# Hidden column tiles from the fourth on one place earlier in the order of three engines

## The chip, the core and the metric

The kernel runs on one core of one Trainium2 chip. The metric is the device time of the whole program in microseconds (us); the time of a kernel is the median of several runs. The engines of the core run side by side, each with its own program in a fixed order, and wait for one another by semaphores: PE is TensorE (matmuls), ACT is ScalarE, DVE is VectorE, POOL is GpSimd, and SP is SyncE, which issues the DMAs here.

## What is computed

128 rows of 64 tokens with 256 features go through four residual layers. Each row picks its own weights by an id.

```python
x = x + lora_B[lang] @ (lora_A[lang] @ x) + lang_embed[lang]        # layer 0
hid = relu(wi @ x + 2 * common_lora_wi(x) + 2 * expert_lora_wi(x))  # layer 1, 1024 hidden columns
x = x + wo @ hid + 2 * common_lora_wo(hid) + 2 * expert_lora_wo(hid)
x = x + weight[expert] @ x + bias[expert]                           # layer 2
z = relu(down_w[profile] @ x + down_b[profile])                     # layer 3
x = x + layernorm(x + up_w[profile] @ z + up_b[profile]) * ln_g[profile] + ln_b[profile]
```

## The kernel before

The rows are sorted by expert and cut into 16 blocks of 8 rows, 512 tokens each. Every product is made of three matmuls on split operands (high part of the weight with high part of the data, low with high, high with low), so each tile that leaves PSUM is evicted twice: ACT writes the high part, then DVE subtracts it and writes the low part.

The order is written out by hand. `step(n, ...)` exists once for each engine, and step n runs three things woven together: the main part of block n (layer 1), the tail of block n-1 (layers 2 and 3, in two halves of four rows) and the front of block n+1 (layer 0 and the expert LoRA's first factor). Step 0 has no tail, step 15 no front, and a last tail follows it. There are no priorities: what an engine does next is what its own `step` says next.

The pieces of PE's program that the text names:
- `hidden(n, par, m)`, called **h m**: hidden column tile m of 8, six matmuls of 512 columns (L532, L533, L537 with `w_wi`) and one with the expert factor (L600), into one of two PSUM banks, `h_bank[m % 2]`. It waits until tile m-2 has been evicted by DVE.
- `outputs(n, par, m)`, called **out m**: eight matmuls (L619 twice, then L532, L533, L537 twice with `w_wo`) that use tile m. It waits for both evictions of tile m and counts `h_used` up.
- `x3_of` (L694), called **x3-0** and **x3-1** for the two halves: layer 2. `x3t` (L704): four transposes of its result, **x3t-0** and **x3t-1**. `z_of` (L718), **z-0** and **z-1**: layer 3 down. `zt` (L726): transposes. `y_of` (L671, L672, L675), **y-0** and **y-1**: layer 3 up. `x2_cols` (L660): the last term of layer 1 for the block before.
- `t0` (w_small), `x1_cols` (L643) and `t1` (L655): the front of the next block.

PE's order in a middle step is: base of h0, out7 of the block before, rest of h0, h1, x2_cols, h2, out0, x3-0, out1, h3, x3t-0, out2, z-0, h4, zt-0, out3, y-0, x3-1, h5, out4, x3t-1, t0, h6, z-1, out5, zt-1, x1_cols, h7, y-1, out6, t1.

Eviction m on ACT (`h`, L912) writes into `hp[:, m % 2]`, the buffer that out m-2 reads. It therefore waits for two things:

```python
            def h(n, m):
                if m >= 2 or not first_block(n):
                    act.wait_ge(h_used, 8 * n + m - 1)
                act.wait_ge(h_psum, 8 * n + m + 1)
```

DVE's part of it (L1218) waits for ACT's. On ACT the same queue holds the tail's evictions: `x3_lo` (two copies into x3lo after x3-0 or x3-1, L886), `x3t` (x3p after the transposes), `z_` (t2f after z), `zt` (zpad, L966, which y needs). On DVE it holds the adds that make the rows of x3 (L1263, L1268, L1269; the first needs the bias rows that SP loads, and PE's transposes wait for the last), then the low parts of x3p (L1273) and zpad (L1297), two adds of the down bias (L1291, L1293), the sum x1 (L1337), `normalize` (L1322, which waits for POOL's rstd) and `x1lo` (L1343), the low part of the next block's x1, for which t1 on PE waits.

Of the kernel before, what the change touches and what calls it, by code (L numbers as in the profile page):

```python
# [73 lines left out]
def build(nc, x_rows, lang, expert, profile, lang_emb, common_small, common_wi_bT, common_wo_a,  # L74
          weights, sub_b, down_b, prof_adds, prof_g, out):
    ctx = ExitStack()
    with ctx:
# [451 lines left out]
        def _(pe):  # L529
# [232 lines left out]
            def step(n, par, main, tail, front):  # L762
                blk_t, blk_f = n - 1, n + 1
                if not main:
                    first_front()
                    return
                hidden_base(n, par, 0)
                if tail:
                    outputs(blk_t, 1 - par, KF - 1)
                hidden_expert(n, par, 0)  # L770
                if first_block(n):
                    pe.wait_ge(factor_split, 4)
                    common(6)
                hidden(n, par, 1)
                if tail:
                    x2_cols(blk_t, 1 - par)
                hidden(n, par, 2)
                if first_block(n):
                    pe.wait_ge(common_added, 3)
                outputs(n, par, 0)  # L780
                if tail:
                    if first_block(blk_t):
                        wait_split(pe)
                    if isinstance(n, int) and n == 3:
                        pe.wait_ge(masks_made, 2)
                    pe.wait_ge(x1_full, 2 * n + 2)
                    pe.wait_ge(t1_masked, n + 1)
                    x3_of(blk_t, 0, experts_of(blk_t, 0))
                outputs(n, par, 1)
                hidden(n, par, 3)  # L790
                if tail:
                    pe.wait_ge(y_rows, 2 * blk_t)
                    x3t(blk_t, 0)
                outputs(n, par, 2)
                if tail:
                    ps = z_of(blk_t, 0)
                hidden(n, par, 4)
                if tail:
                    es = experts_of(blk_t, 1)
                    zt(blk_t, 0)  # L800
                outputs(n, par, 3)
                if tail:
                    y_of(blk_t, 0, ps)
                    x3_of(blk_t, 1, es)
                hidden(n, par, 5)
                outputs(n, par, 4)
                if tail:
                    pe.wait_ge(y_rows, 2 * blk_t + 1)
                    x3t(blk_t, 1)
                if front:  # L810
                    t0(blk_f, 1 - par)
                hidden(n, par, 6)
                if tail:
                    ps = z_of(blk_t, 1)
                outputs(n, par, 5)
                if tail:
                    if front:
                        pe.wait_ge(t0_masked, blk_f + 1)
                    zt(blk_t, 1)
                if front:  # L820
                    x1_cols(blk_f)
                hidden(n, par, 7)
                if isinstance(n, int) and n == 3:
                    pe.wait_ge(x1_full, 2 * blk_f + 2)
                    embeddings(2, list_bank[1], ROWS - FIRST)
                if tail:
                    y_of(blk_t, 1, ps)
                if front:
                    outputs(n, par, 6)
                    t1(blk_f, 1 - par)  # L830
                if isinstance(n, int) and n == 2:
                    listing(2, list_bank[1], ROWS - FIRST)
                if isinstance(n, int) and n == 3:
                    pe.wait_ge(emb_made, 2)
                    pe.wait_ge(ids_made, 2)
# [48 lines left out]
        def _(act):  # L884
# [19 lines left out]
            def late(m):  # L904
                for c in LATE_HI[m]:
                    split_hi(c)
# [103 lines left out]
            def step(n, par, main, tail, front):  # L1010
                blk_t, blk_f = n - 1, n + 1
                if not main:
                    first_front()
                    return
                if tail:
                    t2(blk_t)
                h(n, 0)
                h(n, 1)
                if tail:
                    x2(blk_t, 1 - par, 0)  # L1020
                if front:
                    act.wait_ge(h_psum, 8 * n)
                    x_hi(blk_f, 1 - par)
                h(n, 2)
                if tail:
                    x3_lo(blk_t, 0)
                h(n, 3)
                if tail:
                    x3t(blk_t, 0)
                    x2(blk_t, 1 - par, 1)  # L1030
                    z_(blk_t, 0)
                h(n, 4)
                if first_block(n):
                    late(4)
                if tail:
                    zt(blk_t, 0)
                    x3_lo(blk_t, 1)
                h(n, 5)
                if first_block(n):
                    late(5)  # L1040
                if tail:
                    x3t(blk_t, 1)
                if front:
                    act.wait_ge(x1_psum, 2 * blk_f)
                    t0(blk_f)
                h(n, 6)
                if tail:
                    z_(blk_t, 1)
                    zt(blk_t, 1)
                if front:  # L1050
                    x1_hi_of(blk_f, 1 - par)
                if first_block(n):
                    late(6)
                h(n, 7)
                if isinstance(n, int) and n == 3:
                    row_columns(2, list_bank[1], FIRST, ROWS - FIRST)
                if front:
                    act.wait_ge(h_psum, 8 * n + 8)
                    t1(blk_f)
                if first_block(n):  # L1060
                    late(7)
# [18 lines left out]
        def _(dve):  # L1080
# [306 lines left out]
            def step(n, par, main, tail, front):  # L1387
                blk_t, blk_f = n - 1, n + 1
                if not main:
                    first_front()  # L1390
                    return
                if tail:
                    t2(blk_t)
                h(n, 0)
                h(n, 1)
                if tail:
                    x2(blk_t, 1 - par)
                    x2lo(blk_t, 1 - par, 0)
                h(n, 2)
                if tail:  # L1400
                    x3_(blk_t, 0)
                h(n, 3)
                if tail:
                    x3t(blk_t, 0)
                    x2lo(blk_t, 1 - par, 1)
                    z_(blk_t, 0)
                    zt_bias(blk_t, 0)
                h(n, 4)
                if first_block(n):
                    late(4)  # L1410
                if tail:
                    zt(blk_t, 0)
                    y_(blk_t, 0)
                    stat(blk_t, 0)
                    x3_(blk_t, 1)
                h(n, 5)
                if first_block(n):
                    late(5)
                if tail:
                    dve.wait_ge(y_stats, 2 * blk_t + 1)  # L1420
                    x3t(blk_t, 1)
                    aggregate(0)
                if front:
                    dve.wait_ge(t1_lo, blk_f)
                    t0(blk_f)
                    t0lo(blk_f)
                h(n, 6)
                if tail:
                    z_(blk_t, 1)
                    zt_bias(blk_t, 1)  # L1430
                if front:

                    if tail:
                        dve.wait_ge(x2_lo, 2 * blk_t + 2)
                    x1_sum(blk_f, 1 - par)
                if tail:
                    zt(blk_t, 1)
                    normalize(blk_t, 0)
                if front:
                    x1lo(blk_f, 1 - par)  # L1440
                h(n, 7)
                if front:
                    t1(blk_f)
                if tail:
                    y_(blk_t, 1)
                    stat(blk_t, 1)
                    dve.wait_ge(y_stats, 2 * blk_t + 2)
                if front:
                    t1lo(blk_f)
                if tail:  # L1450
                    aggregate(1)
                if isinstance(n, int) and n == 2:
                    place_rest()
                if tail and front:
                    normalize(blk_t, 1)
                if isinstance(n, int) and n == 2:
                    make_masks(2, list_bank[1], FIRST, ROWS - FIRST)
# [246 lines left out]
```

## Time and profile before

| | us |
|---|---|
| median of 3 runs | 905.87 |
| lowest and highest | 905.17, 906.5 |
| the profiled execution, its own time | 908.61 |
| its span, first to last instruction | 906.9 |
| PE, DVE, POOL, ACT busy | 745.7, 525.9, 351.6, 268.3 |

The profile is one execution. Matmuls overlap: a matmul of 512 columns is recorded with about 0.39 us, but the next starts 0.23 us after it. Where the text speaks of how long a piece of PE's program lasts, it counts from its first start to the next piece's first start. A time in brackets behind a row is idle time of that engine ahead of the row, with what ended it; on PE it counts from the end of the last matmul and so is some 0.16 us less than the delay of the start. "Granted clock" is the share of TensorE's full speed: 1.00 is 2.4 GHz and 0.50 is 1.2 GHz.

### The profile page before, as it was taken

How to read it: one execution, taken by the hardware profiler on the slowest of the kernel's cores; microseconds unless marked ns; L12 is line 12 of the kernel's file. 1: busy time of each engine (PE TensorE's matmuls, PEld its weight loads, DVE VectorE, ACT ScalarE, POOL GpSimd, SP SyncE). 2: the span in 40 equal slices, each digit the busy share in tenths (PEclk: the TensorE clock that was granted, in tenths of full speed). 3: DMA queues.
4: the chain of work that ended last, by engine and by line, in shares of the span. 5: the costliest groups of instructions: out<-in, count | busy, mean ns of one | idle time of the engine just before them, and what ended most of it. 6: DMA issues, size and time to landing. Idle time of an engine off the chain costs nothing.

```text
span 906.9 us, 14406 instructions
## 1 busy us (share of the span) xinstructions
PE 745.7 (82%) x3616; PEld 601.3 (66%) x3617; DVE 525.9 (58%) x974; ACT 268.3 (30%) x488; POOL 351.6 (39%) x421
## 2 busy tenths in 40 slices
PE   1269695775998989899998989989989989899963
PEld 1158584664786767677776767777767767677852
DVE  6248454446665665657475664657475656556655
ACT  4134331321333332233323232323323332323320
POOL 2204767565334242334334242334343343423243
PEclk9679897887999999899999999999999999999976
DMA  7565410511515152251515152342515251523231
GB/s 214 194 164 170 110 40 20 132 47 42 129 46 133 49 116 83 76 122 47 132 41 135 39 125 71 81 115 52 136 41 132 51 133 48 129 67 85 56 105 23
DMA packets 108926, 84.60 MB, mean 93 GB/s; under 512 B 54604, under 2 KB 95832, under 8 KB 108760
## 3 DMA queue, kind: packets, MB, share of 16 engines
q1 hardware_dynamic: 108888, 84.15, 36.1%
q8 instruction: 17, 0.28, 0.1%
q14 instruction: 21, 0.17, 0.1%
HBM read 71.77 MB, written 12.32 MB: 93 GB/s over the span
## 4 chain that ended last, share of the span: by engine, by line
SPq 40%; issue 20%; POOL 13%; PE 11%; DVE 7%; DMA 6%; ACT 2%; POOLq 0%; DVEq 0%; ACTq 0%
SPq L421 17%; SPq L456 6%; SPq L414 6%; SPq L349 4%; SPq L396 4%; DMA adds<-in_prof_adds 3%; POOL y L1595 2%; SPq L410 2%; POOL x L1599 2%; POOL y L1611 2%; POOL tree L1533 2%; PE bank L532 2%; PE bank L537 2%; PE bank L533 2%; POOL rstd L1605 1%
## 5 line engine op out<-in xcount | busy, mean ns | idle before, releaser
L1595 POOL TENSOR_TENSOR y<-x,adds 128x512 f32<-128x512 f32 x31 | 39.9, 1286 | 217.4 <-DMA adds<-in_prof_adds 165.2
L1218 DVE SCALAR_TENSOR_TENSOR hp<-bank,hp 128x512 fp32r<-128x512 f32 x128 | 86.6, 686 | 58.3 <-ACT hp L912 56.8
L532 PE MATMUL bank<-x1p,w_wi 128*128 128x512 f32 x256 | 105.9, 414 | 0.0
L537 PE MATMUL bank<-x1p,w_wi 128*128 128x512 f32 x256 | 104.7, 409 | 0.0
L532 PE MATMUL bank<-hp,w_wo 128*128 128x512 f32 x256 | 104.6, 409 | 0.0
L533 PE MATMUL bank<-x1p,w_wi 128*128 128x512 f32 x256 | 104.5, 408 | 0.0
L533 PE MATMUL bank<-hp,w_wo 128*128 128x512 f32 x256 | 103.9, 406 | 0.0
L537 PE MATMUL bank<-hp,w_wo 128*128 128x512 f32 x256 | 103.5, 404 | 0.0
L912 ACT ACTIVATE hp<-bank 128x512 fp32r<-128x512 f32 x128 | 74.2, 590 | 63.0 <-PE bank L600 58.4
L619 PE MATMUL bank<-hp,w_a 128*128 128x512 f32 x252 | 87.1, 429 | 4.4 <-DVE hp L1218 3.8
L1573 POOL TENSOR_TENSOR x1p<-x_in,x1p 128x1024 fp32r<-128x1024 f32 x15 | 36.1, 2404 | 119.5 <-ACT x1p L886 119.5
L1611 POOL TENSOR_TENSOR y<-y,gains 128x512 f32<-128x512 f32 x31 | 41.5, 1337 | 94.8 <-DVE y L1322 92.4
L694 PE MATMUL bank<-w_sub,x2p 128*128 x496 | 65.3, 285 | 4.0 <-DVE x2p L1249 4.0
L1263 DVE TENSOR_TENSOR x3lo<-x3lo,sub_bias 128x512 f32<-128x512 f32 x31 | 28.6, 921 | 67.4 <-DMA sub_bias<-in_sub_b 46.9
L694 PEld LDWEIGHTS bank<-w_sub,x2p 128*128 128x128 f32 x496 | 63.2, 192 | 5.9 <-issue 4.4
L704 PE MATMUL bank<-ident,x 128*128 128x128 f32 x128 | 23.7, 315 | 50.6 <-DVE x L1269 50.2
L532 PEld LDWEIGHTS bank<-x1p,w_wi 128*128 128x128 f32 x256 | 50.4, 197 | 13.1 <-DVE hp L1218 3.9
L532 PEld LDWEIGHTS bank<-hp,w_wo 128*128 128x128 f32 x256 | 50.9, 199 | 11.8
L533 PEld LDWEIGHTS bank<-hp,w_wo 128*128 128x128 f32 x256 | 50.6, 198 | 11.8
L886 ACT ACTIVATE x3lo<-bank 64x512 f32<-64x512 f32 x62 | 36.7, 593 | 72.9 <-PE bank L694 72.3
L537 PEld LDWEIGHTS bank<-hp,w_wo 128*128 128x128 f32 x256 | 50.4, 197 | 11.8
L537 PEld LDWEIGHTS bank<-x1p,w_wi 128*128 128x128 f32 x256 | 50.5, 197 | 11.5
(232 smaller groups left out, 1475.0 us busy)
## 6 DMA issues: line engine op xcount, KB each, us to landing
adds<-in_prof_adds SPq DMA_DIRECT2D x124, 128.0 KB, 2.9
w_a<-a_tables SPq DMA_DIRECT2D x32, 320.0 KB, 3.9
w_b<-b_tables SPq DMA_DIRECT2D x128, 80.0 KB, 3.5
x_in<-in_x_rows SPq DMA_DIRECT2D x128, 64.0 KB, 1.9
out_rows<-y SPq DMA_DIRECT2D x128, 64.0 KB, 2.0
sub_bias<-in_sub_b SPq DMA_DIRECT2D x124, 64.0 KB, 2.7
gains<-in_prof_g SPq DMA_DIRECT2D x124, 64.0 KB, 2.5
y<-in_weights SPq DMA_DIRECT2D x5, 512.0 KB, 3.7
```

Of the source, the lines that this page charges most:

```text
L414: sp.dma_start(f32(w_b[p0:p0 + RANK, par, :]), b_tables[part, bass.ds(e * RANK, RANK), :]).then_inc(w_landed, 16)
L421: sp.dma_start(dst[q, r // 2, :], row.partition_broadcast(SEQ)).then_inc(landed, 16)
L456: sp.dma_start(out[bass.ds(rows[r] * SEQ, SEQ), :], y[q, half, (r // 2) * D:(r // 2 + 1) * D]).then_inc(out_stored[half], 16)
L532: nc.tensor.matmul(bank, w(0), x(0), start=first, stop=False)
L533: nc.tensor.matmul(bank, w(1), x(0), start=False, stop=False)
L537: return nc.tensor.matmul(bank, w(0), x(1), start=False, stop=last)
L619: last = nc.tensor.matmul(t2_bank[:, :], tile_a(par, m), hid(part), start=m == 0 and part == 0, stop=m == KF - 1 and part == 1)
L694: last = nc.tensor.matmul(bank_of[half][odd][:, t * D:(t + 1) * D], both, w_sub[:, part, bass.ds(es[r] * D + k * EXPERTS * D, D)], start=k ...
L912: nc.scalar.activation(hp[:, m % 2, 0, :], h_bank[m % 2][:, :], ACT.Relu).then_inc(h_hi, 1)
L1218: V.scalar_tensor_tensor(out=hp[:, m % 2, 1, :], in0=h_bank[m % 2][:, :], scalar=0.0, in1=f32(hp[:, m % 2, 0, :]), op0=ALU.max, op1=ALU.su ...
L1595: G.tensor_tensor(y[:, half, :].rearrange("p (t c) -> p t c", c=D), x3v, bases_of[own][:, :, 0:D], ALU.add).then_inc(y_base, 1)
L1611: G.tensor_tensor(y[:, half, :], y[:, half, :], gains[:, :, :].rearrange("p t c -> p (t c)"), ALU.mult).then_inc(y_gained, 1)
```

## The change

No instruction is added, taken away or resized. On PE, h3 moves from behind out1 to ahead of x3-0, h4 to behind out1, h5 to where h4 stood, h6 to where h5 stood, and h7 from behind x1_cols to behind z-1; out5 moves ahead of z-1, and out6 ahead of y-1. The new order from h2 on is: h2, out0, h3, x3-0, out1, h4, x3t-0, out2, z-0, h5, zt-0, out3, y-0, x3-1, h6, out4, x3t-1, t0, out5, z-1, h7, zt-1, x1_cols, out6, y-1, t1.

On ACT and DVE each eviction from the fourth on moves likewise. The lines that say so, cut to the calls that change place:

```diff
                 outputs(n, par, 0)
+                hidden(n, par, 3)
                 if tail:
...
                     x3_of(blk_t, 0, experts_of(blk_t, 0))
                 outputs(n, par, 1)
-                hidden(n, par, 3)
+                hidden(n, par, 4)
...
-                hidden(n, par, 4)
+                hidden(n, par, 5)
...
-                hidden(n, par, 5)
+                hidden(n, par, 6)
                 outputs(n, par, 4)
...
                 if front:
                     t0(blk_f, 1 - par)
-                hidden(n, par, 6)
+                outputs(n, par, 5)
                 if tail:
                     ps = z_of(blk_t, 1)
-                outputs(n, par, 5)
+                hidden(n, par, 7)
...
                 if front:
                     x1_cols(blk_f)
-                hidden(n, par, 7)
+                    outputs(n, par, 6)
...
                 if front:
-                    outputs(n, par, 6)
                     t1(blk_f, 1 - par)
...
                 h(n, 2)
+                h(n, 3)
                 if tail:
                     x3_lo(blk_t, 0)
-                h(n, 3)
+                h(n, 4)
+                if first_block(n):
+                    late(4)
                 if tail:
                     x3t(blk_t, 0)
                     x2(blk_t, 1 - par, 1)
                     z_(blk_t, 0)
-                h(n, 4)
...
```

ACT, from the eviction of tile 2 in step 3 on. The names are `hp` for a tile's high part and `bank0`, `bank1` for its two PSUM banks (even and odd tiles). Before:

```order
L912 ACTIVATE hp<-bank0 128x512
L886 ACTIVATE x3lo<-bank5 64x512
L886 ACTIVATE x3lo<-bank7 64x512
L912 ACTIVATE hp<-bank1 128x512
L886 ACTIVATE x3p<-bank6 128x8x64
L886 ACTIVATE x2p<-x1 128x2x2x64 x2
L886 ACTIVATE t2f<-bank7 128x256
L886 ACTIVATE t2f<-bank5 128x256
L912 ACTIVATE hp<-bank0 128x512
L966 ACTIVATE zpad<-t2f 128x4x64
```

After:

```order
L912 ACTIVATE hp<-bank0 128x512
L912 ACTIVATE hp<-bank1 128x512
L886 ACTIVATE x3lo<-bank5 64x512
L886 ACTIVATE x3lo<-bank7 64x512
L912 ACTIVATE hp<-bank0 128x512
L886 ACTIVATE x3p<-bank6 128x8x64
L886 ACTIVATE x2p<-x1 128x2x2x64 x2
L886 ACTIVATE t2f<-bank7 128x256
L886 ACTIVATE t2f<-bank5 128x256
L912 ACTIVATE hp<-bank1 128x512
L966 ACTIVATE zpad<-t2f 128x4x64
```

The eviction of tile 3 (`hp<-bank1`) now stands ahead of the two `x3lo` copies, that of tile 4 (`hp<-bank0`) ahead of `x3p`, and that of tile 5 (`hp<-bank1`) ahead of `zpad`.

DVE, the last third of a step, from the bias adds of the second half on; `hp<-bank1` is the low part of tile 7. Before:

```order
L1291 TENSOR_TENSOR t2f<-bank6,row_cols 128x256
L1293 TENSOR_TENSOR t2f<-bank6,t2f 128x256
L1336 ISA
L1337 TENSOR_TENSOR x1<-bank5,x_in 128x512
L1336 REGISTER_ALU
L1337 TENSOR_TENSOR x1<-bank7,x_in 128x512
L1297 SCALAR_TENSOR_TENSOR zpad<-t2f,zpad 128x4x64
L1322 TENSOR_SCALAR y<-y,mv,rstd 128x256 x2
L1343 TENSOR_TENSOR x1p<-x1,x1p 128x1024
L1217 REGISTER_ALU
L1218 SCALAR_TENSOR_TENSOR hp<-bank1,hp 128x512
```

After (lines of the file have moved by one):

```order
L1219 SCALAR_TENSOR_TENSOR hp<-bank1,hp 128x512
L1292 ISA
L1292 TENSOR_TENSOR t2f<-bank6,row_cols 128x256
L1294 TENSOR_TENSOR t2f<-bank6,t2f 128x256
L1337 ISA
L1338 TENSOR_TENSOR x1<-bank5,x_in 128x512
L1337 REGISTER_ALU
L1338 TENSOR_TENSOR x1<-bank7,x_in 128x512
L1298 SCALAR_TENSOR_TENSOR zpad<-t2f,zpad 128x4x64
L1323 TENSOR_SCALAR y<-y,mv,rstd 128x256 x2
L1344 TENSOR_TENSOR x1p<-x1,x1p 128x1024
```

The low part of tile 7 went from behind `x1p<-x1,x1p` (x1lo) to ahead of the bias adds, so the seven rows between them come one eviction later.

## Rows read from the trace of the kernel before

**Rows 1.** The page, busy time by engine.

```profile
PE 745.7 (82%) x3616; PEld 601.3 (66%) x3617; DVE 525.9 (58%) x974; ACT 268.3 (30%) x488; POOL 351.6 (39%) x421
```

**Rows 2.** PE timeline, steps 4 to 15: start us, us, row, [idle before <-releaser].

```profile
277.05 0.74 PE L660 MATMUL bank<-t2s,w_b 128*128 128x512 f32 x2 [1.98 <-DVE t2s L1230]
...
289.22 0.63 PE L704 MATMUL bank<-ident,x 128*128 128x128 f32 x4 [1.00 <-DVE x L1269]
...
305.90 0.63 PE L704 MATMUL bank<-ident,x 128*128 128x128 f32 x4 [1.93 <-DVE x L1269]
...
790.05 0.63 PE L704 MATMUL bank<-ident,x 128*128 128x128 f32 x4 [0.55 <-DVE x L1269]
...
807.07 0.63 PE L704 MATMUL bank<-ident,x 128*128 128x128 f32 x4 [1.78 <-DVE x L1269]
...
827.80 0.74 PE L660 MATMUL bank<-t2s,w_b 128*128 128x512 f32 x2 [1.98 <-DVE t2s L1230]
```

**Rows 3.** PE timeline, step 7, columns as above.

```profile
426.91 0.73 PE L660 MATMUL bank<-t2s,w_b 128*128 128x512 f32 x2 [1.96 <-DVE t2s L1230]
...
434.48 0.62 PE L619 MATMUL bank<-hp,w_a 128*128 128x512 f32 x2
...
437.68 0.40 PE L600 MATMUL bank<-t1s,w_b 128*128 128x512 f32 x1
438.64 0.63 PE L704 MATMUL bank<-ident,x 128*128 128x128 f32 x4 [0.57 <-DVE x L1269]
...
440.96 1.32 PE L718 MATMUL bank<-w_down,x3p 128*128 x8
...
443.89 0.66 PE L726 MATMUL bank<-ident,t2f 128*128 128x128 f32 x4
...
446.23 0.38 PE L671 MATMUL bank<-w_up,zpad 128*128 x1
...
448.09 1.98 PE L694 MATMUL bank<-w_sub,x2p 128*128 x16
...
455.47 0.97 PE L704 MATMUL bank<-ident,x 128*128 128x128 f32 x4 [1.97 <-DVE x L1269]
...
463.33 0.63 PE L726 MATMUL bank<-ident,t2f 128*128 128x128 f32 x4
...
469.55 1.08 PE L655 MATMUL bank<-x1p,w_a 128*128 128x512 f32 x4
```

**Rows 4.** ACT timeline, step 7.

```profile
434.68 1.20 ACT L886 ACTIVATE x3lo<-bank 64x512 f32<-64x512 f32 x2 [0.16 <-PE bank L694]
438.11 0.60 ACT L912 ACTIVATE hp<-bank 128x512 fp32r<-128x512 f32 x1 [2.24 <-PE bank L600]
439.37 0.60 ACT L886 ACTIVATE x3p<-bank 128x512 fp32r<-128x512 f32 x1 [0.66 <-PE bank L704]
...
445.68 0.42 ACT L966 ACTIVATE zpad<-t2f 128x256 fp32r<-128x256 f32 x1 [1.16 <-DVE t2f L1293]
```

**Rows 5.** DVE timeline, step 7.

```profile
440.00 0.69 DVE L1273 TENSOR_TENSOR x3p<-bank,x3p 128x512 fp32r<-128x512 f32 x1 [0.56 <-ACT x3p L886]
...
453.20 0.69 DVE L1263 TENSOR_TENSOR x3lo<-x3lo,sub_bias 128x512 f32<-128x512 f32 x1 [3.44 <-DMA sub_bias<-in_sub_b]
...
464.11 0.42 DVE L1291 TENSOR_TENSOR t2f<-bank,row_cols 128x256 f32<-128x256 f32 x1 [0.93 <-PE bank L726]
...
467.32 2.31 DVE L1343 TENSOR_TENSOR x1p<-x,x1p 128x1024 fp32r<-128x1024 f32 x1
```

**Rows 6.** DVE timeline, end of step 1.

```profile
149.68 0.73 DVE L1322 TENSOR_SCALAR y<-y,mv,rstd 128x256 f32<-128x256 f32 x2 [11.02 <-POOL rstd L1605]
```

**Rows 7.** PE in stretches: us, busy (x), granted clock, DMA share, GB/s.

```profile
250.00:850.00 600.00, 544.14 (x2715) 0.96 0.35 88
100.00:250.00 150.00, 112.98 (x535) 0.84 0.31 74
...
428.20:431.60 3.40, 3.40 (x10) 0.52 0.43 120
```

More of the change, by code:

```diff
@@ L1031, in step @@
                     z_(blk_t, 0)
-                h(n, 4)
+                h(n, 5)
                 if first_block(n):
-                    late(4)
+                    late(5)
                 if tail:
@@ L1037, in step @@
                     x3_lo(blk_t, 1)
-                h(n, 5)
+                h(n, 6)
                 if first_block(n):
-                    late(5)
+                    late(6)
                 if tail:
@@ L1045, in step @@
                     t0(blk_f)
-                h(n, 6)
                 if tail:
                     z_(blk_t, 1)
+                h(n, 7)
+                if tail:
                     zt(blk_t, 1)
@@ L1051, in step @@
                     x1_hi_of(blk_f, 1 - par)
-                if first_block(n):
-                    late(6)
-                h(n, 7)
                 if isinstance(n, int) and n == 3:
@@ L1399, in step @@
                 h(n, 2)
+                h(n, 3)
                 if tail:
                     x3_(blk_t, 0)
-                h(n, 3)
+                h(n, 4)
+                if first_block(n):
+                    late(4)
                 if tail:
@@ L1407, in step @@
                     zt_bias(blk_t, 0)
-                h(n, 4)
+                h(n, 5)
                 if first_block(n):
-                    late(4)
+                    late(5)
                 if tail:
@@ L1415, in step @@
                     x3_(blk_t, 1)
-                h(n, 5)
-                if first_block(n):
-                    late(5)
+                h(n, 6)
                 if tail:
@@ L1426, in step @@
                     t0lo(blk_f)
-                h(n, 6)
                 if tail:
                     z_(blk_t, 1)
+                h(n, 7)
+                if tail:
                     zt_bias(blk_t, 1)
@@ L1440, in step @@
                     x1lo(blk_f, 1 - par)
-                h(n, 7)
                 if front:
```

## The prediction

> **What bounds the kernel now.** I read the busy times of the page first: PE is busy for 745.7 us of 906.9, no other engine for more than 526 [rows 1]. So PE's program sets the time, and the question is where PE waits. The PE timeline answers that. From step 4 to step 15 the same piece, x2_cols, starts at 277.05 and at 827.80: eleven steps in 550.75 us, 50.1 each [rows 2]. Three waits return in every one of them. x2_cols waits 2.0 for DVE (t2s). x3t-0 waits between 0.55 and 1.96; the eleven rows, of which the first and the last stand in [rows 2], add up to 12.18, mean 1.11. x3t-1 waits 1.61 in the mean (eleven rows, 17.72 in all). The other work of a step runs without a gap. Then I laid the three engines of one step, step 7, side by side [rows 3 to 5]. The reader is to see how little slack there is between an eviction and the piece of PE that needs it, since this is what an order-only change moves.
>
> **The rule that decides.** Eviction m on ACT waits for out m-2, because it overwrites that buffer. Before, each eviction stood in ACT's queue where out m-2 was long done: the eviction of tile 3 started at 438.11, 0.20 after h3's last slot ended (437.68 + 0.23), and waited for nothing but h3 [rows 3, 4]. After, h m stands before out m-2 on PE or just behind out m-3, and ACT's queue has eviction m ahead of a tail piece that PE wants soon. So ACT now waits for out m-2 with the tail piece behind it. I go through the five places. Zero is the start of out1, 434.48 [rows 3]; out1 and h3 together last 3.43, that is 15 matmuls of 0.23: 1.83 for an out and 1.60 for an h.
>
> Place 1, x3t-0. Before, x3_lo starts 0.20 after x3-0 ends (434.68), and x3t-0 starts 3.96 after that (438.64), against a cover of out1 and h3 of 3.43 [rows 3, 4]. After, eviction 3 stands ahead of x3_lo and needs out1: it starts at 1.83 + 0.20, takes 0.60, x3_lo starts at 2.63 and x3t-0 at 6.59. The cover is out1 and h4, again 3.43, so the delay is 3.2 where it was 1.11 + 0.16 = 1.3 in the mean. Plus 1.9, bounds 1.5 (ACT's pieces overlap by 0.1, the bias add runs alone) and 2.3.
>
> Place 2, z-0. Before, ACT's x3p starts as soon as the transposes are there, and out2 covers the rest: z-0 follows 2.32 after x3t-0 with no wait [rows 3, 4]. After, eviction 4 stands ahead of x3p and needs out2, the very piece that was the cover. From the end of out2: 0.20, the eviction 0.60, x3p's 0.63 to DVE's start (439.37 to 440.00), DVE 0.69, and 0.15 to PE [rows 4, 5]. Plus 2.3, bounds 2.0 and 2.4.
>
> Place 3, y-0. Before, zpad starts at 445.68 under out3 [rows 4], and y-0 lasts 1.86 with a small wait of its own [rows 3]. After, eviction 5 stands ahead of zpad and needs out3. From out3's end: 0.20 + 0.60, zpad 0.42, so y's first four matmuls (0.46) start at 1.3; DVE must end its part of eviction 5 (1.52) and its own zpad part (0.46), so the rest starts at 2.1 and lasts 0.9. y-0 ends 3.0 after out3, against 1.86. Plus 1.2, bounds 0.9 and 1.5.
>
> Place 4, x3t-1: a gain. Here the bias rows that SP loads came last (DVE waited 3.44 until 453.20 [rows 5]), and x3t-1 started at 455.47, 2.14 after out4 ended. The loads follow SP's queue, which doesn't move. Places 1 to 3 move x3-1 by 5.4, so the rows have landed, and only the chain of place 1 is left: 0.20 + 3.96 - 3.43 = 0.7. Before, the mean was 1.61 + 0.16 = 1.8. Minus 1.05.
>
> Place 5, t1. The low part of tile 7 now stands ahead of the bias adds on DVE. Before, these began 0.78 after zt-1 (463.33 to 464.11), and x1lo ended at 469.63, 6.30 after zt-1 [rows 3, 5], just in time for t1 at 469.55, whose first two matmuls don't need it. After, h7 ends as zt-1 starts, ACT's and DVE's eviction end 1.35 later, the adds come 0.57 later, and x1lo ends at 6.87, t1's second half starts at 7.0. But h7 has left the stretch from zt-1 to t1, which shrinks from 6.22 to 4.62, and the second half would be due at 5.08. Plus 1.9, with y-1's short wait for zpad inside it. The lower bound is 0.8, if x1lo takes 1.2 instead of its 2.31. Also zt-1 has h7 (1.60) as its cover where it had out5 (1.83): plus 0.1.
>
> **The sum.** A middle step gets 1.9 + 2.3 + 1.2 - 1.05 + 1.9 + 0.1 = 6.35, and steps 4 to 14 get 70. Step 3 had nearly no wait at x3t-1 (0.15), so it gets 8.0. Step 15 has no front; y-1 follows zt-1 directly and waits about 2 for the bias adds and zpad: 8.7. In step 1 DVE sat 11.0 us waiting for POOL's rstd [rows 6], and POOL for the second half's rows: the delays of z-0 and y-0 pass through (3.5), t1's vanishes, and x3t-0 there waits for a load. Step 2 also hangs on POOL's binning, 0.5. Step 0 has no tail; only t1's shorter cover is left, 1.3. Total 92. x2_cols keeps its 2.0: its chain starts at t1 and everything between moves with it. The move itself, the same 3616 matmuls in another order, costs nothing. The profiled execution took 908.61, of which 906.9 is the span, and the median of the runs is 905.87, 2.7 less. 908.6 + 92 - 2.7 = 998.
>
> **The clock.** PE's granted clock is 0.96 over 250 to 850, but 0.84 over 100 to 250, where PE had longer waits [rows 7]. In step 7, after the wait of 1.96 at 426.91, the granted clock was 0.52 over 428.2 to 431.6: the level of 1.2 GHz, while PE was busy without a gap [rows 3, 7]. So waits of 2 us, with work on both sides, can bring the clock down here, and the change adds 3.2, 2.3, 1.9 and a bit over 1 to a step that keeps its 2.0. Price: at worst the clock falls to the 0.84 of the early stretch; then a third of a 56 us step is at half speed, 18 us, of which PE works 0.8, losing 7 against 2 now, plus 5. At best nothing. I take the middle, 2.5 in each of 13 steps, 33 us. Forecast: 998 + 33 = 1031.
>
> The Trainium skill has a rule that speaks against this term: TensorE: Matmul & The Clock Gate, section Part 1: The HAM clock gate, says that the array drops to 1.2 GHz after at least one whole idle window, and stays at 2.4 GHz when it has been busy. By that rule read strictly, waits that are broken by work cost only their own length, and the sum would be 998. The trace does not agree for the wait of 1.96 us.
>
> **The rivals.**
> A, waits without a clock loss: the five places cost what they cost, and the granted clock stays at 0.96. For it: at the other end of step 7, PE ran at full speed after a wait of 0.57. Against: the row of 0.52. Time 998, and with the lower bounds of all places (about 4.0 a step instead of 6.35, 61 in all) 965.
> B, a deep clock loss: places 1 and 2 are only 2.3 apart, the low clock lasts through both and through z-0, h5 and out3. Plus 5 per step: 998 + 65 = 1063, with the upper bounds 1075.
> C, faster: eviction m doesn't hold the tail up, since out m-2 is done in time. It decides at place 1: if eviction 3 could start before x3-0 ends, x3_lo would not move, x3t-0 would keep its 1.3, and the hidden tiles would be ready early. Left would be place 4 with the bias rows hidden, minus 1 in 11 steps, and the shorter delays behind it: 892. Against it: ACT waits on `h_used` for out1, and out1 stands behind x3-0 in the new order as in the old.
> D, no change: the new waits take only the place of the old ones. It would need x2_cols' 2.0 and x3t-1's 1.8 and x3t-0's 1.3 to vanish fully against 9.3 of new delay; the sum forbids it.
>
> **How the numbers follow.** Forecast with both terms (1005 to 1062) 0.64; A 0.24, of it 0.04 under 980; B 0.08; C 0.03; D 0.01. The forecast's time is 1031. The range 980 to 1065 holds the forecast, most of A and the lower edge of B, 0.85; I count some of that off for what I have not seen, and keep it. What a measurement of this kernel can tell from no change is about 0.2%. Faster by more than that 0.03, within it 0.01, slower 0.96.
>
> **What would show it.** A middle step of 56 to 59 us instead of 50.1. On PE: x3t-0 with an idle time of about 3.0 behind DVE's x3 add, z-0 with 2.1 behind DVE's x3p, y-0 with 1.1 behind ACT's zpad, t1 with 1.7 behind x1lo, x3t-1 down to 0.6, x2_cols still 2.0. On ACT: evictions 3, 4 and 5 start 0.20 after out1, out2 and out3 end. The granted clock over the middle steps between 0.84 and 0.93. Wrong would be: z-0 without a wait (then ACT's queue does not hold x3p up), a clock of 0.96 (then A), or a step under 53 us.

## The result, and the profile after

| | before | after |
|---|---|---|
| median of 4 runs, us | 905.52 | 1020.61 |
| lowest and highest, us | 903.82, 906.5 | 1014.35, 1022.04 |
| ratio (95% interval) | | 1.126 (1.121 to 1.131) |
| the profiled execution and its span, us | 908.61, 906.9 | 1022.04, 1020.3 |
| granted clock, mean of the span | 0.915 | 0.906 |

The change costs 115 us. In the page of the kernel after, PE is still the engine that is busy most; compare [rows 1].

```profile
PE 785.9 (77%) x3616; PEld 625.9 (61%) x3617; DVE 512.9 (50%) x974; ACT 266.8 (26%) x488; POOL 347.4 (34%) x421
```

The same 3616 matmuls are busy 40 us longer, so part of the loss is not waiting. To separate the two parts I take the same eleven steps of both kernels, from the start of x2_cols in step 4 to its start in step 15, in the view by stretches (stretch, its length, PE busy, number of matmuls, granted clock). Before:

```profile
277.00:827.80 550.80, 497.17 (x2465) 0.96 0.36 89
```

After:

```profile
294.40:929.30 634.90, 525.61 (x2465) 0.92 0.31 78
```

A step went from 50.1 to 57.7 us, 84.1 in eleven steps. Time outside the busy time rose from 53.6 to 109.3: 55.7, or 5.1 per step, are new waits. The same 2465 matmuls were busy 28.4 longer, 2.6 per step. Not all of that is the clock: the last matmul ahead of a wait counts as busy for 0.16 beyond its slot, and a step has three waits more than before, so about 0.5 belongs to the waits and 2.1 is left for the clock. The steps up to the fourth added 17.4 (294.4 against 277.0), step 15 and the last tail 11.9.

The groups of PE in these two stretches (xcount | busy, mean ns | idle ahead of them, with its releaser) show which pieces wait. Before, two pieces did; the 29.9 are x3t-0 and x3t-1 together. Picked out of the list:

```profile
L718 PE MATMUL bank<-w_down,x3p 128*128 x176 | 27.4, 300 | 0.0
L704 PE MATMUL bank<-ident,x 128*128 128x128 f32 x88 | 15.1, 298 | 29.9 <-DVE x L1269 29.9
L655 PE MATMUL bank<-x1p,w_a 128*128 128x512 f32 x44 | 11.9, 391 | 0.0
L660 PE MATMUL bank<-t2s,w_b 128*128 128x512 f32 x23 | 9.1, 474 | 24.8 <-DVE t2s L1230 24.8
```

After, five do, again picked out:

```profile
L718 PE MATMUL bank<-w_down,x3p 128*128 x176 | 33.0, 345 | 25.2 <-DVE x3p L1274 25.2
L671 PE MATMUL bank<-w_up,zpad 128*128 x88 | 24.0, 294 | 12.6 <-ACT zpad L966 12.6
L704 PE MATMUL bank<-ident,x 128*128 128x128 f32 x88 | 17.9, 340 | 32.9 <-DVE x L1270 32.7
L655 PE MATMUL bank<-x1p,w_a 128*128 128x512 f32 x44 | 14.9, 421 | 15.7 <-DVE x1p L1344 15.7
L660 PE MATMUL bank<-t2s,w_b 128*128 128x512 f32 x23 | 8.6, 450 | 23.8 <-DVE t2s L1231 23.8
```

z-0 (L718), y-0 (L671) and t1 (L655) had no wait and have one. Inside L704 the two pieces changed places: in the mean of the eleven steps x3t-0 went from 1.1 to 2.8 and x3t-1 from 1.6 to 0.2. x2_cols kept its 2.0. One step on PE:

```profile
465.64 0.73 PE L660 MATMUL bank<-t2s,w_b 128*128 128x512 f32 x2 [1.98 <-DVE t2s L1231]
...
481.15 1.08 PE L704 MATMUL bank<-ident,x 128*128 128x128 f32 x4 [2.72 <-DVE x L1270]
...
484.50 0.39 PE L537 MATMUL bank<-hp,w_wo 128*128 128x512 f32 x1
487.18 2.00 PE L718 MATMUL bank<-w_down,x3p 128*128 x8 [2.29 <-DVE x3p L1274]
...
494.99 0.38 PE L671 MATMUL bank<-w_up,zpad 128*128 x1 [1.16 <-ACT zpad L966]
...
502.35 0.63 PE L704 MATMUL bank<-ident,x 128*128 128x128 f32 x4 [0.25 <-DVE x L1270]
...
515.59 0.74 PE L655 MATMUL bank<-x1p,w_a 128*128 128x512 f32 x2 [1.42 <-DVE x1p L1344]
```

And ACT beside it:

```profile
476.93 0.60 ACT L912 ACTIVATE hp<-bank 128x512 fp32r<-128x512 f32 x1 [3.27 <-PE bank L537]
477.55 1.20 ACT L886 ACTIVATE x3lo<-bank 64x512 f32<-64x512 f32 x2
485.00 0.60 ACT L912 ACTIVATE hp<-bank 128x512 fp32r<-128x512 f32 x1 [6.25 <-PE bank L537]
485.50 0.59 ACT L886 ACTIVATE x3p<-bank 128x512 fp32r<-128x512 f32 x1
```

This is the mechanism of the rule that decides. The last slot of out2 starts at 484.50 and ends 0.23 later; eviction 4 starts at 485.00, and only then x3p, whose transposes start at 481.15, ahead of out2. PE, with nothing of its own left, waits for DVE's part of x3p until 487.18. In the same way eviction 3 (476.93) starts when out1 is through, and x3lo behind it. Compare ACT before [rows 4], where eviction 3 waited for h3 alone.

Stretches of the same step behind x3t-0's wait, behind z-0's, behind x2_cols' and around y-0's (columns as above):

```profile
481.10:483.90 2.80, 2.75 (x9) 0.50 0.42 127
486.90:490.60 3.70, 3.42 (x12) 0.55 0.23 68
465.40:468.90 3.50, 3.26 (x9) 0.70 0.52 102
491.00:499.00 8.00, 6.84 (x46) 1.00 0.21 70
```

Right behind x3t-0's wait, and again from z-0 on, the granted clock is at or near 0.50, the level of 1.2 GHz, and z-0 lasts 2.00 where it took 1.32 in [rows 3]. Behind y-0's wait of 1.16 it is 1.00.

### The profile page after: what moved, and what is told of

The parts are those of the page before. It is cut to its first block, busy times and chain, and to the rows that moved or that the text cites. A ratio compares the mean times of both kernels' runs of the same rounds, so it can differ in the third digit from the quotient of the medians.

```text
span 1020.3 us, 14406 instructions
## 1 busy us (share of the span) xinstructions
PE 785.9 (77%) x3616; PEld 625.9 (61%) x3617; DVE 512.9 (50%) x974; ACT 266.8 (26%) x488; POOL 347.4 (34%) x421
## 4 chain that ended last, share of the span: by engine, by line
PE 46%; DVE 21%; issue 10%; ACT 8%; POOL 7%; SPq 4%; DMA 2%; DVEq 0%; ACTq 0%; POOLq 0%
PE bank L532 8%; PE bank L533 7%; PE bank L537 7%; PE bank L694 5%; PE bank L619 4%; PE bank L718 4%; ACT x3lo L886 3%; DVE x1p L1344 3%; PE bank L704 2%; DVE x3lo L1264 2%; DVE x L1270 2%; ACT hp L912 2%; DVE x L1338 2%; POOL tree L1535 2%; ACT x1p L886 2%
## 5 line engine op out<-in xcount | busy, mean ns | idle before, releaser
L532 PE MATMUL bank<-x1p,w_wi 128*128 128x512 f32 x256 | 113.8, 444 | 5.2 <-DVE hp L1219 5.2
L537 PE MATMUL bank<-x1p,w_wi 128*128 128x512 f32 x256 | 109.8, 429 | 0.0
L533 PE MATMUL bank<-x1p,w_wi 128*128 128x512 f32 x256 | 109.4, 427 | 0.0
L619 PE MATMUL bank<-hp,w_a 128*128 128x512 f32 x252 | 92.5, 452 | 0.6 <-DVE x L1245 0.6
L718 PE MATMUL bank<-w_down,x3p 128*128 x248 | 47.5, 349 | 34.1 <-DVE x3p L1274 34.1
L718 PEld LDWEIGHTS bank<-w_down,x3p 128*128 128x128 f32 x248 | 42.3, 243 | 42.9 <-issue 41.6
L532 PEld LDWEIGHTS bank<-x1p,w_wi 128*128 128x128 f32 x256 | 53.9, 210 | 20.0 <-DVE hp L1219 10.7
L704 PE MATMUL bank<-ident,x 128*128 128x128 f32 x128 | 26.2, 341 | 50.5 <-DVE x L1270 50.2
L655 PE MATMUL bank<-x1p,w_a 128*128 128x512 f32 x64 | 23.5, 454 | 51.2 <-DVE x1p L1344 31.0
L537 PEld LDWEIGHTS bank<-x1p,w_wi 128*128 128x128 f32 x256 | 53.8, 210 | 13.5
L532 PEld LDWEIGHTS bank<-hp,w_wo 128*128 128x128 f32 x256 | 53.2, 208 | 12.8
L533 PEld LDWEIGHTS bank<-x1p,w_wi 128*128 128x128 f32 x256 | 54.6, 213 | 9.6
```

The costliest lines, as they stand in the source:

```text
L532: nc.tensor.matmul(bank, w(0), x(0), start=first, stop=False)
L533: nc.tensor.matmul(bank, w(1), x(0), start=False, stop=False)
L537: return nc.tensor.matmul(bank, w(0), x(1), start=False, stop=last)
L619: last = nc.tensor.matmul(t2_bank[:, :], tile_a(par, m), hid(part), start=m == 0 and part == 0, stop=m == KF - 1 and part == 1)
L704: last = nc.tensor.transpose(bank_of[half][:, k * HT + t * P:k * HT + (t + 1) * P], x3[:, half, t * D + k * P:t * D + (k + 1) * P], ident[ ...
L718: last = nc.tensor.matmul(bank, x3p_own[own][:, k, r, :, :].rearrange("p s c -> p (s c)"), both, start=k == 0, stop=k == KD - 1)
```

## The experiments

My theory: each eviction that is placed too early holds the tail piece behind it in its queue, and the waits, coming two or three us apart, cost clock on top. The rivals are that PE's own new order costs something, that the clock fell for another reason, and that other waits would have taken the place of any that is removed. Each run was compared with runs of the kernel before on its own chip (their medians lay between 903.7 and 904.4).

### Whose order is it: PE's alone

PE's program as after, ACT and DVE as before.

```diff
 # ACT, DVE: back to the order before
-                h(n, 3)
                 if tail:
                     x3_lo(blk_t, 0)
-                h(n, 4)
+                h(n, 3)
...
```

> PE keeps the changed order, ACT and DVE go back to the order of before, so that no eviction that waits for an out stands ahead of a tail piece. My theory (the queue on ACT holds the tail up): the waits at z-0 and y-0 vanish, x3t-0 falls from an idle time of 2.7 to about 1.1, x3t-1 goes back to about 1.6; t1 keeps about 0.9 of its 1.43, since h7 no longer covers the sum of x1 and its low part, 0.9 x 14 = 13 us. Time 915 to 930. Rival (the order of PE's matmuls itself costs, whatever the evictions do): within 1% of the changed kernel, 1010 to 1030.

Measured: 912.21, ratio 1.009 (1.006 to 1.012), a little under the range. PE's new order costs some 8 of the 115 us; the other 108 (1020.61 against 912.21) come from the evictions' places on ACT and DVE. The stretch of eleven steps, and t1's group in it:

```profile
277.60:832.40 554.80, 494.39 (x2465) 0.97 0.34 89
L655 PE MATMUL bank<-x1p,w_a 128*128 128x512 f32 x44 | 15.0, 421 | 12.0 <-DVE x1p L1343 12.0
```

z-0 and y-0 start without a wait, as before the change. t1's wait is there with the evictions in their old places: 12.0 of the 15.7 that it has in the kernel after. So place 5 is for the most part PE's order, h7 having left the matmuls that cover x1lo. That it costs so little here is because the two x3t waits are 7.0 shorter than before (22.9 for 29.9) and the granted clock is 0.97 where it was 0.96.

### One place at a time, from the kernel after

Each of these puts one eviction back on ACT and DVE, just behind the tail piece that it was held to delay, and leaves all else as after.

```diff
 # eviction 3 behind x3_lo (ACT) and x3_ (DVE)
-                h(n, 3)
                 if tail:
                     x3_lo(blk_t, 0)
+                h(n, 3)
```

> The changed kernel, with eviction 3 on ACT and DVE put back behind the copies and adds of x3-0. My theory: idle time at x3t-0 falls from 2.7 to 0.6, the other places keep theirs (z-0 2.3, y-0 1.2, t1 1.4), x3t-1 may rise as its bias rows are less early. 2.1 x 13 = 27 us less, with up to 10 more from the clock: 983 to 995. Rival (places are not independent, the time goes to the next wait): within 1% of 1020.

```diff
 # eviction 4 behind x3t
+                if tail:
+                    x3t(blk_t, 0)
                 h(n, 4)
...
-                    x3t(blk_t, 0)
```

> The changed kernel, with eviction 4 put back behind the eviction of the transposes x3t-0 alone. My theory: z-0's idle time of 2.3 vanishes, all other places stay. 2.3 x 14 = 32 us less, with up to 15 more from the clock, since two waits no longer stand close together: 973 to 990. Rival (the time goes to the next wait): within 1% of 1020.

```diff
 # eviction 5 behind zt
+                if tail:
+                    zt(blk_t, 0)
                 h(n, 5)
...
-                    zt(blk_t, 0)
```

> The changed kernel, with eviction 5 put back behind zpad, the eviction that y-0 waits for. My theory: y-0's idle time of 1.16 and its inner wait vanish, the others stay: 1.3 x 14 = 18 us less, with up to 5 more from the clock: 997 to 1003. Rival (the time goes to x3t-1, whose bias rows are then earlier needed): 1012 to 1020.

```diff
 # eviction 7 behind x1_hi_of (ACT) and x1lo (DVE)
-                h(n, 7)
...
+                h(n, 7)
```

> The changed kernel with the eviction of tile 7 on DVE and ACT put back behind the low part of x1. My theory: t1's idle time falls from 1.43 to the 1.1 that it had with PE's order alone changed, nothing else moves: 0.3 x 12 = 4 us less, 1012 to 1018. The rest of place 5 is PE's order, not the eviction's place. Rival (the eviction's place made most of it): t1's wait nearly gone, 1.4 x 12 = 17 us less, 1003.

| put back | time (ratio) | less than after | stretch of 11 steps | PE busy in it | clock |
|---|---|---|---|---|---|
| eviction 3 | 971.11 (1.075) | 49.5 | 590.0 | 504.2 | 0.96 |
| eviction 4 | 968.87 (1.072) | 51.7 | 594.0 | 501.3 | 0.96 |
| eviction 5 | 986.02 (1.094) | 34.6 | 606.8 | 508.6 | 0.94 |
| eviction 7 | 1001.2 (1.110) | 19.4 | 614.5 | 508.0 | 0.95 |

The intervals of the ratios are 0.004 to 0.006 to either side. The last three columns are of the profiled executions: that of the kernel after is the slowest of its four (1022.04), those with eviction 3 and with eviction 7 back are the fastest of theirs (965.9 and 996.13), so their gains in the stretch come out some us larger than the medians say.

With eviction 4 or 5 back, z-0's or y-0's wait is gone; with eviction 3 back, x3t-0's falls from 2.8 to 0.5 in the mean. The other waits of the kernel after stay. One step with eviction 3 back:

```profile
466.28 0.63 PE L704 MATMUL bank<-ident,x 128*128 128x128 f32 x4 [0.37 <-DVE x L1270]
471.05 1.68 PE L718 MATMUL bank<-w_down,x3p 128*128 x8 [2.30 <-DVE x3p L1274]
478.96 0.38 PE L671 MATMUL bank<-w_up,zpad 128*128 x1 [1.16 <-ACT zpad L966]
```

and with eviction 4 back, where z-0 has no row here since it doesn't wait:

```profile
464.40 1.08 PE L704 MATMUL bank<-ident,x 128*128 128x128 f32 x4 [2.73 <-DVE x L1271]
471.09 0.66 PE L726 MATMUL bank<-ident,t2f 128*128 128x128 f32 x4 [0.30 <-DVE t2f L1284]
474.75 0.38 PE L671 MATMUL bank<-w_up,zpad 128*128 x1 [1.16 <-ACT zpad L966]
```

There zt-0 has got a wait of its own, 0.30 in this step and 0.7 in the mean.

So the map from eviction to wait is shown one by one for evictions 3, 4 and 5. Eviction 7 makes only the smaller part of t1's wait, which falls from 1.43 to the 1.10 that PE's order alone gives it. Eviction 6 was not put back by itself; in the kernel after, z-1, the piece behind it, has no wait.

Two things miss. First, the times came out lower than expected, and the table says why: in every case 17 to 24 us of the stretch's gain are busy time, most of it clock. With eviction 7 back, t1's wait gives 3.6 us in eleven steps, but the same matmuls are busy 17.6 less; about 6 us of the difference may be the choice of execution. Second, the four gains add up to 155 us, more than the 108 there are to be had. In the stretch, the time outside PE's busy time falls by 23.5, 16.6, 11.1 and 2.8, together 54, against 48.9 with all of them back (the kernel with PE's order alone); the busy time falls by 21.4, 24.3, 17.0 and 17.6, together 80, against 31.2. The excess is mainly clock: what neighbouring waits cost together can be given back only once.

### The clock, measured by itself

The kernel after, with nothing put back, but with extra matmuls of 512 columns where PE waits: 11 ahead of x3t-0, 9 ahead of z-0, 4 ahead of y-0, 6 ahead of t1. They write into banks that the next piece overwrites, so they do no work that counts.

```diff
+            def fill(bank, count):
+                for _ in range(count):
+                    nc.tensor.matmul(bank[:, :], w_wi[:, 0, 0:P], w_wo[:, 0, 0:512], start=True, stop=True)
...
+                    fill(x3t_bank[0], 11)
                     x3t(blk_t, 0)
                 outputs(n, par, 2)
                 if tail:
+                    fill(z_bank[0][0], 9)
                     ps = z_of(blk_t, 0)
```

> The changed kernel with extra matmuls of 512 columns that PE runs just ahead of its waits: 11 ahead of x3t-0, 9 ahead of z-0, 4 ahead of y-0, 6 ahead of t1 (from block 2 on), each into a PSUM bank that the next piece overwrites. They last about as long as the waits they stand in, so they add nothing and only keep PE busy. My theory (about 2.5 us of a step's 7.6 are lost to the 1.2 GHz clock after the waits): the granted clock of the middle stretch rises from 0.92 to 0.97 or more, and the time falls by 25 to 35 us, 985 to 997. Rival (the clock costs nothing, the 2.5 us are other waits that I didn't list): 1015 to 1030.

Measured: 982.4, ratio 1.088 (1.085 to 1.091), 38 us less than the kernel after with 30 matmuls a step more. One step and the stretch:

```profile
464.53 2.69 PE L649 MATMUL bank<-w_wo,w_wi 128*128 128x512 f32 x11
467.42 0.66 PE L710 MATMUL bank<-ident,x 128*128 128x128 f32 x4 [0.20 <-DVE x L1279]
469.76 2.25 PE L649 MATMUL bank<-w_wo,w_wi 128*128 128x512 f32 x9
472.22 1.34 PE L724 MATMUL bank<-w_down,x3p 128*128 x8 [0.21 <-DVE x3p L1283]
```

```profile
288.90:889.10 600.20, 566.85 (x2794) 0.99 0.32 82
```

x3t-0 and z-0 still wait a little for DVE (0.20 and 0.21) after the 11 and the 9 extra matmuls, so DVE is no earlier than these take to run; PE only isn't idle meanwhile. The clock rose from 0.92 to 0.99 and z-0 is back at 1.34. Nothing was taken out of any chain, so what came back can only be the clock: that it follows from PE's idle time is shown. In the eleven steps the gain is 34.7 us (634.9 to 600.2), more than the clock's part of the change there, because the filled kernel ends above the clock of before (0.99 against 0.96).

### Place 1 alone

PE's order as after, and of the evictions only the third ahead of x3_lo and x3_.

```diff
 # from the kernel with PE's order alone
+                h(n, 3)
                 if tail:
                     x3_lo(blk_t, 0)
-                h(n, 3)
```

> PE in the changed order, ACT and DVE in the order of before, except that eviction 3 stands ahead of the copies and adds of x3-0: place 1 alone. My theory: the idle time at x3t-0 goes from 0.6 to 2.7, 2.1 x 13 = 27 us over the 912.2 of that kernel without it, and the clock takes a further 0.5 to 1.5 a step, 946 to 958. Rival (a wait's price in clock is the same whether others stand near it, about 2 us a step as taking it out of the changed kernel gave): 965.

Measured: 932.23, ratio 1.032 (1.029 to 1.035), under the range. The wait came as forecast (2.7), but a middle step grew by only 0.7 us (51.17 against 50.44), 8 in eleven; the profiled spans differ by 13.5 (926.7 against 913.2), the medians by 20. The 6.5 between the last two is the choice of execution: the profiled one is the fastest of its four here (928.52), the slowest of its five there (914.96). Why the step grew so little, a row ahead of x3t-1 shows:

```profile
462.40 0.69 DVE L1263 TENSOR_TENSOR x3lo<-x3lo,sub_bias 128x512 f32<-128x512 f32 x1 [1.79 <-ACT x3lo L886]
```

DVE's bias add of the second half waits for ACT here, not for SP's bias rows as in [rows 5], and x3t-1's own wait fell from 1.5 to 0.2 in the mean. The second half was bound by a DMA that doesn't move, so the first 1.3 us of a delay ahead of it are free. It is place 4 of the prediction: a credit that whichever place comes first uses up.

### Freeing t1

Can t1's wait be had for nothing? PE's order as after, evictions as before, and DVE's `x1lo` ahead of `normalize`:

```diff
                 if tail:
                     zt(blk_t, 1)
-                    normalize(blk_t, 0)
                 if front:
                     x1lo(blk_f, 1 - par)
+                if tail:
+                    normalize(blk_t, 0)
```

> PE in the changed order, ACT and DVE in the order of before, and on DVE the low part of the next x1 ahead of the normalisation of the first half. Theory: x1's low part then no longer runs beside POOL's product with the gains and takes 1.2 instead of 2.3 us, it starts 0.7 earlier, and t1's wait of 1.1 vanishes: 12 us less than 912.2, 898 to 902. Rival (POOL's product and with it SP's queue come later by 1.2 to 1.9, and the bias rows for x3-1 land later): x3t-1's wait grows by as much as t1's shrinks, 908 to 916.

Measured: 931.17, ratio 1.029 (1.025 to 1.033), slower than with PE's order alone and outside both ranges; only the rival's direction held. t1's wait went, but the wait moved to other pieces:

```profile
445.63 0.50 PE L532 MATMUL bank<-x1p,w_wi 128*128 128x512 f32 x1 [1.17 <-DVE hp L1218]
448.93 0.63 PE L704 MATMUL bank<-ident,x 128*128 128x128 f32 x4 [1.43 <-DVE x L1269]
486.20 0.73 PE L660 MATMUL bank<-t2s,w_b 128*128 128x512 f32 x2 [2.68 <-DVE t2s L1230]
```

The three rows, picked out, are h4's first matmul, x3t-0 and x2_cols. Ahead of the first two, ACT sits on a load, with tile 2's eviction and `x3_lo` queued behind it:

```profile
443.31 1.06 ACT L886 ACTIVATE x1p<-x_in 128x1024 fp32r<-128x1024 f32 x1 [5.53 <-DMA x_in<-in_x_rows]
```

In the eleven steps the same copy waits 5.3 to 5.8 here and 1.8 to 3.6 in the kernel before. A likely reason, not tested by itself, is that the rows that POOL normalizes come later, and with them the stores and loads behind them in SP's queue.

### Does the loss lock to where the steps fall

From step 6 to step 13 the steps of the kernel after repeat at 57.9 to 58.2 us. With after's own waits, 2 or 4 extra matmuls ahead of z-1 lengthen the step by about 0.5 and 0.9 us of plain work, and shift all that follows.

```diff
                 if tail:
+                    for _ in range(2):
+                        nc.tensor.matmul(z_bank[1][0][:, :], w_wi[:, 0, 0:P], w_wo[:, 0, 0:512], start=True, stop=True)
                     ps = z_of(blk_t, 1)
```

> The changed kernel with 2 extra matmuls of 512 columns ahead of z-1 in each step, where PE does not wait. They cost 0.46 us a step of plain work, 7 us over 15 steps. Theory L (the steps of the changed kernel repeat at 57.9 to 58.2 us with the slow stretches always on the same pieces; a step of another length lets them fall elsewhere, as in undo5, where the clock gave back 17 us that the waits do not explain): the time does not rise, 1000 to 1020, and PE's busy time per original matmul falls. Theory M (the clock loss depends on the waits alone, and these are unchanged): 1024 to 1030.

> As pad2 with 4 extra matmuls, 0.92 us a step and 14 us over 15 steps of plain work. Theory L: 1005 to 1025, with the slow stretches moving through the step. Theory M: 1031 to 1038.

Measured: 1018.26, ratio 1.128 (1.123 to 1.133), with two; 1030.5, ratio 1.138 (1.134 to 1.143), with four. Two cost nothing that shows, four 10 us for 14 of work. The clock was 0.92 and 0.91 over the eleven steps. The first lies in theory L's range, the second under theory M's and above L's, so the theories are not told apart. The clock's share may move by some us when the step changes by tenths; the four runs of the kernel after alone spread over 1014 to 1022.

### Is there a version faster than both

From the kernel before, its steady wait of 2.0 at x2_cols: DVE's `normalize` of the second half stood ahead of the t2 chain and waited for POOL's rstd. It moves behind it:

```diff
                 if tail:
                     t2(blk_t)
+                    if not first_block(blk_t):
+                        normalize(blk_t - 1, 1)
...
-                if tail and front:
-                    normalize(blk_t, 1)
```

> The kernel before, with one thing moved on DVE: the normalisation of a block's second half, which waits 1.1 us for POOL and takes 0.7, goes behind the eviction chain t2 for which x2_cols on PE waits 2.0 us in every step of every version. Theory: x2_cols' wait falls by 1.2 to 1.8 us, 14 steps, and with it part of the clock loss that follows it: 880 to 892. Rival (POOL's product with the gains and the store come later, and the rows that SP loads after them arrive later at x3-0 and x3-1, so the wait only moves): 898 to 906.

Measured: 901.47 (10 runs) against 904.39 (13 runs), ratio 0.9975 (0.9955 to 0.9996). It is the only one that beats the kernel before, by 3 us, in the rival's range. x2_cols' wait went whole, h2 got one of 0.5 just behind it, and x3t-0's grew from 1.1 to 2.9. The ACT row and the PE row:

```profile
428.86 1.06 ACT L886 ACTIVATE x1p<-x_in 128x1024 fp32r<-128x1024 f32 x1 [4.20 <-DMA x_in<-in_x_rows]
```

```profile
434.52 0.66 PE L704 MATMUL bank<-ident,x 128*128 128x128 f32 x4 [2.98 <-DVE x L1269]
```

It is the mechanism of the change again, from a DMA: ACT sits 4.20 us on a load with tile 2's eviction and `x3_lo` queued behind it. So I moved that row behind `x3_lo`:

```diff
-                if front:
-                    act.wait_ge(h_psum, 8 * n)
-                    x_hi(blk_f, 1 - par)
                 h(n, 2)
                 if tail:
                     x3_lo(blk_t, 0)
+                if front:
+                    x_hi(blk_f, 1 - par)
```

> The kernel early_t2 with one more move, on ACT: the copy of the next block's input, which there waited 4.2 us for a load with x3-0's evictions queued behind it, goes behind these evictions. Theory S (the step is held by SP's queue: its loads run one after another from the product with the gains on, and the bias rows for x3-1 end it): x3t-0's idle time falls from about 3.0 to 1, x3t-1's grows from about 1.1 to 3, the time stays, 895 to 903. Theory Q (the queue on ACT was the last cause): x3t-0's wait falls and nothing takes its place, 2 us in 12 steps, 872 to 880.

Measured: 926.67, ratio 1.025 (1.023 to 1.028). x3t-0's wait went, and x3t-1's grew to 4.7 in this step, 5.2 in the mean, behind SP's bias rows. DVE and PE:

```profile
463.09 0.69 DVE L1262 TENSOR_TENSOR x3lo<-x3lo,sub_bias 128x512 f32<-128x512 f32 x1 [6.19 <-DMA sub_bias<-in_sub_b]
```

```profile
465.35 1.09 PE L704 MATMUL bank<-ident,x 128*128 128x128 f32 x4 [4.69 <-DVE x L1268]
```

x3t-0's wait fell as both theories had it, but no gain came. Theory S had SP's bias rows as the next bound, which was right, but no loss of time. Why the step grew to 51.4 us, longer than the 50.1 of before, isn't settled; a plausible cause, not tried, is that `x_in` is let go later and SP's loads follow it.

## Why the prediction was right, and where its sizes were off

**The sign and the sum.** 1031 was forecast, 1020.61 measured, inside 980 to 1065. The step was forecast at 56 to 59 us and took 57.7.

**The rule that decides**, that the eviction waits for the out of two tiles ago with the tail piece behind it, held at places 1, 2 and 3, shown by putting the evictions back one by one. Place 5 has another cause, which the prediction also named: 1.1 of t1's wait are PE's order, and the later adds on DVE make 0.3. Below are the terms of a middle step, in us. The measured ones are delays, as the prediction counts them: idle time, from the group rows and one-step rows above, plus 0.16 where a wait is new.

| term | forecast | measured |
|---|---|---|
| 1, x3t-0 | +1.9 | +1.7 (2.77 for 1.11) |
| 2, z-0 | +2.3 | +2.45 (25.2 / 11, and 0.16) |
| 3, y-0 | +1.2 | +1.15 (starts 1.3 late, lasts 1.69 where it lasted 1.86) |
| 4, x3t-1 | −1.05 | −1.4 (0.21 for 1.61) |
| 5, t1 | +1.9 | +1.6 (15.7 / 11, and 0.16) |
| zt-1 | +0.1 | +0.1 |
| all waits | 6.35 | 5.5 |
| clock | 2.5 | 2.1 |
| the step | 8.85 | 7.65 (84.1 / 11) |

Outside the eleven steps the prediction had 22 us of waits and 5 of clock; 29.3 were measured (17.4 and 11.9).

**The terms that were mis-sized** are the clock by 0.4, place 4 and place 5 by some 0.3 each, and place 1 by 0.2. Two rows of DVE from the same step of the kernel after, the bias add of x3-0 and x1lo:

```profile
478.88 0.69 DVE L1264 TENSOR_TENSOR x3lo<-x3lo,sub_bias 128x512 f32<-128x512 f32 x1 [0.63 <-ACT x3lo L886]
513.24 2.29 DVE L1344 TENSOR_TENSOR x1p<-x,x1p 128x1024 fp32r<-128x1024 f32 x1
```

Step 7 of the kernel before, from whose rows place 1 was priced, had a longer bias add:

```profile
436.00 1.06 DVE L1263 TENSOR_TENSOR x3lo<-x3lo,sub_bias 128x512 f32<-128x512 f32 x1 [0.76 <-ACT x3lo L886]
```

It takes 1.07 to 1.50 in the eleven steps of before and 0.69 from step 6 on after. That is what place 1 got too much, and what its lower bound of 1.5 had; ACT's pieces, the other part of that bound, didn't overlap (eviction 3 starts at 476.93, `x3lo` at 477.55). In place 4 I left 0.7 of delay where 0.2 of idle, some 0.4 of delay, remained, since it's the same chain. In place 5 the adds on DVE came 0.42 later instead of 0.57 (1.20 after zt-1, at 510.05), and y-1's short wait for zpad, which the working counts in, didn't come in the middle steps. x1lo took 2.29, as in [rows 5], so the lower bound (an x1lo of 1.2) wasn't reached.

**The clock.** Half its worst case was taken as a guess, and about 2.1 was measured, so that the size came near was luck in part. That the cause is the waits is shown by the kernel with the filled waits. Rival A, waits at their own length alone, would have given 998, or less (its lower bounds add up to 4.25 a step, where the prediction has about 4.0, so its 965 is some us low; nothing hangs on that). It falls, since filling PE's idle time, and nothing else, gave 38 us back. The rule of the Trainium skill weighed there (TensorE: Matmul & The Clock Gate, Part 1: The HAM clock gate), read strictly, would have kept the clock at full speed between short waits; the rows at 481.10 (0.50) and 486.90 (0.55) stand against that reading. Rival B's deep loss didn't come: from 491 to 499 the clock was back at 1.00, through h5, out3 and y-0's wait.

**Rivals C and D.** C decides at place 1, on whether eviction 3 could start before x3-0 ends. It started at 476.93, 0.28 after out1's last slot ended. D would have needed x2_cols' 2.0 to vanish; it was 1.98.

**What I had wrong in the way of adding.** The prediction priced the places as a sum. Together that worked, since each price had its neighbours in place. But the parts aren't independent: put back singly, the four evictions return 155 us where all of them together return 108, and place 1, priced at 1.9 a middle step, costs 0.7 when it is alone, because place 4's gain comes with it. Two things couple them: the bias rows ahead of x3t-1, which come at a time that the evictions don't move, and the clock loss that neighbouring waits share.

## What to carry to other kernels

In a queue that runs in order, an instruction is safe only where everything it waits for is done before the piece behind it is wanted; look for the wait that isn't the obvious one, here the buffer of two tiles ago, and ask on which piece of the bound engine it hangs. A wait of 2 us on PE can cost more than its length, as the clock may fall behind it, so filling or removing one can return more than it shows; price parts one at a time only to find causes, not to add them up. Where a load that the change doesn't move bounds the next piece, the first part of a delay is free (here 1.3 us), and a gain may be lost again behind the load (here nearly all of 2.0 us).

## What the runs showed of the hardware that was not expected

- With eviction 7 back, t1's wait is 0.33 us shorter and the others are nearly as they were, but the same 2465 matmuls took 508.0 us instead of 525.6, at a granted clock of 0.95 instead of 0.92. Some 6 us of this may lie in which executions were profiled; the medians too fell by 19.4 where the wait explains some 4. So the clock's loss doesn't follow from the total of the waits alone. What else it hangs on isn't settled by the two padded kernels.
- DVE's subtraction x1lo took 2.31 us before (467.32 in [rows 5]) and 1.23 with `normalize` behind it. The POOL product `y*gains` ran beside it in the first case and began after it in the second. Before, POOL:

```profile
467.25 1.29 POOL L1611 TENSOR_TENSOR y<-y,gains 128x512 f32<-128x512 f32 x1 [7.21 <-DVE y L1322]
```

With `normalize` behind x1lo, DVE and POOL:

```profile
476.11 1.23 DVE L1343 TENSOR_TENSOR x1p<-x,x1p 128x1024 fp32r<-128x1024 f32 x1 [0.79 <-ACT x1p L886]
```

```profile
478.07 1.30 POOL L1612 TENSOR_TENSOR y<-y,gains 128x512 f32<-128x512 f32 x1 [7.29 <-DVE y L1322]
```

  The Trainium skill (GPSIMD Engine Reference, section Specifications) says that GpSimd and VectorE share the interface to SBUF and contend when a DVE instruction has two inputs there, as x1lo has. The two rows agree with that.
